# Attention over paged keys and values: keys gathered transposed, values by indirect gathers, and one subtraction moved to the end of GpSimd's step

**Profile.** How to read it: one execution, slowest core, us unless ns; L and a number is a source line. 1 busy time by engine, 2 the same in 40 slices (tenths; PEclk the granted TensorE clock), 3 DMA queues, 4 the chain that set the end, 5 groups by cost and what they waited for, 6 DMA issues and landing times.

```text
span 1271.4 us, 32257 instructions
## 1 busy us (share of the span) xinstructions
PE 1225.2 (96%) x7192; PEld 1058.8 (83%) x7192; DVE 863.7 (68%) x2134; ACT 740.4 (58%) x2002; POOL 729.4 (57%) x863
## 2 busy tenths in 40 slices
PE   5987999999999999999999999999999999999987
PEld 3666888888888888888888888888888888888765
DVE  5454766676776667777666777666667766676656
ACT  3323666666666666666666666666666666666522
POOL 3565666555556655555665555666555566555425
PEclk9997999999999999999999999999999999999999
DMA  7875333333333333333332333333333333333102
GB/s 263 281 267 190 121 118 120 124 97 105 119 119 119 123 108 97 117 119 119 121 120 94 111 119 119 119 124 104 99 119 119 119 122 112 96 116 119 35 17 100
DMA packets 97434, 156.57 MB, mean 123 GB/s; under 512 B 21881, under 2 KB 54778, under 8 KB 96386
## 3 DMA queue, kind: packets, MB, share of 16 engines
q1 hardware_dynamic: 97122, 156.12, 37.2%
q10 hardware_dynamic: 288, 0.19, 0.0%
HBM read 145.71 MB, written 10.51 MB: 123 GB/s over the span
## 4 chain that ended last, share of the span: by engine, by line
PE 88%; DVE 2%; issue 1%; ACT 1%; POOL 1%; DVEq 0%; ACTq 0%; POOLq 0%
PE slot L860 18%; PE ring L829 11%; PE slot L159 7%; PE slot L161 7%; PE slot L160 7%; PE o_bank L159 6%; PE o_bank L160 6%; PE o_bank L161 6%; PE wo_bank L159 5%; PE wo_bank L160 5%; PE wo_bank L161 5%; PE ring L903 2%; PE ring L911 2%; PE ring L787 1%; PE slot L942 1%
## 5 line engine op out<-in xcount | busy, mean ns | idle before, releaser
L1138 POOL TENSOR_SCALAR prob<-prob,rsum 128x640 f32<-128x640 f32 x256 | 200.3, 803 | 356.4 <-DVE rsum L1271 356.4
L991 ACT CAST pt_hi<-ring 128x512 fp32r<-128x512 f32 x320 | 187.7, 588 | 205.0 <-PE ring L829 205.0
L1186 DVE TENSOR_TENSOR pt_lo<-ring,pt_hi 128x512 fp32r<-128x512 f32 x320 | 220.3, 688 | 76.2 <-ACT pt_hi L991 70.4
L1048 ACT ACTIVATE prob<-score,nbias,rms 128x640 f32<-128x640 f32 x256 | 236.3, 923 | 25.3 <-DVE nbias L1265 25.1
L1261 DVE CUSTOM_DVE_ANT_0 score<-slot,mask 128x640 f32<-128x640 f32 x256 | 208.6, 815 | 2.9 <-PE slot L860 2.9
L829 PE MATMUL ring<-ident,prob 128*128 128x128 f32 x1280 | 191.1, 272 | 0.0
L829 PEld LDWEIGHTS ring<-ident,prob 128*128 128x128 f32 x1280 | 156.7, 140 | 35.1
L159 PE MATMUL slot<-w_hi,x1ts 128*128 (+1 forms) x512 | 179.6, 351 | 3.1 <-PEq L187 3.1
L161 PE MATMUL slot<-w_hi,x1ts 128*128 (+1 forms) x512 | 174.3, 340 | 0.0
L160 PE MATMUL slot<-w_lo,x1ts 128*128 (+1 forms) x512 | 173.1, 338 | 0.0
L1114 POOL TENSOR_TENSOR qk_rot<-qk_cos,qk_sin 128x640 f32<-128x640 f32 x64 | 99.9, 1562 | 85.3 <-DVE qk_sin L1229 85.3
(11 more groups left out here) (172 smaller groups left out, 2536.6 us busy)
## 6 DMA issues: line engine op xcount, KB each, us to landing
kv<-in_kv SPq DMA_DIRECT2D x1024, 32.0 KB, 1.6
x1ts<-x1t_scratch SPq DMA_DIRECT2D x64, 512.0 KB, 3.2
mask<-mask_scratch SPq DMA_DIRECT2D x64, 320.0 KB, 4.3
raw<-in_weights SPq DMA_DIRECT2D x63, 320.0 KB, 3.9
rope<-rope_scratch SPq DMA_DIRECT2D x64, 256.0 KB, 4.1
wc<-in_adapter_w SPq DMA_DIRECT2D x8, 1024.0 KB, 5.9
x1t_scratch<-x1t SPq DMA_DIRECT2D x8, 512.0 KB, 5.3
raw_a<-in_weights SPq DMA_DIRECT2D x9, 320.0 KB, 6.1
```

The lines of the kernel that those rows point to most:

```text
L991: nc.scalar.copy(pt_hi[u][:, :], ring[kt % 2][:, :]).then_inc(ev[f"pt_hi_out{kt}"], 1)
L1048: nc.scalar.activation(prob[i0][:, h, :], score[h % 2][:, :], ACT.Exp, bias=nbias[:, h:h + 1], scale=rms[i0][:, h:h + 1], accum_out=psum_r ...
L1138: last = nc.gpsimd.tensor_scalar(prob[i0][:, h, :], prob[i0][:, h, :], rsum[:, h:h + 1], 1.0, ALU.mult, ALU.mult)
L1186: nc.vector.tensor_tensor(pt_lo[u][:, :], ring[kt % 2][:, :], pt_hi[u][:, :].bitcast(F32), ALU.subtract).then_inc(ev[f"pt_lo_out{kt}"], 1)
```

**Timings so far.**

- time, median of 3 (lowest to highest): 1274.34 us (1273.03 to 1276.78)
- profiled execution: its time, its span: 1273.27 us, 1271.4 us
- granted TensorE clock, mean over the span: 0.992
- TensorE matmuls busy: 1225.2 us, 96%
- VectorE busy: 863.7 us, 68%
- ScalarE busy: 740.4 us, 58%
- POOL busy: 729.4 us, 57%
- data moved: 156.57 MB, 123 GB/s

**Task.**

```python
B, S, HID, D, HQ, HK, PAGES, PSIZE, NPP = 8, 128, 512, 128, 32, 8, 64, 32, 16
q, k, v = x1 @ Wq.T, x1 @ Wk.T, x1 @ Wv.T          # by heads of D = 128
q, k = rope(rmsnorm(q)), rope(rmsnorm(k))
L = NPP * PSIZE                                     # 512 cached tokens
kc = k_cache[block_table].reshape(B, L, HK, D)      # k_cache: PAGES, PSIZE, HK, D
vc = v_cache[block_table].reshape(B, L, HK, D)
k_all, v_all = concatenate([kc, k], 1), concatenate([vc, v], 1)
scores = einsum('bqhd,bkhd->bhqk', q, repeat(k_all, 4)) * D ** -0.5
scores = where(valid, scores, -1e30)
o = einsum('bhqk,bkhd->bqhd', softmax(scores), repeat(v_all, 4))
y = o.reshape(B, S, HQ * D) @ Wo.T
```

**Patch.** The host hands over the keys with each page transposed (`k_pages`), the values as rows (`v_rows`), and the page of each row of a step. SP loads the transposed pages straight into `kraw`, where a page is 128 partitions by 32 elements; TensorE's four transposes of the keys go, and ScalarE and VectorE split the keys from `kraw`. POOL gathers the values with four indirect DMAs a step, two steps ahead, at row numbers that VectorE makes in the first layer; the first two steps' values are gathered there too. SP's loads of a step stand in another order. `w_lo` moves in POOL's step from before the scaling of the probabilities to the end, behind the split of the values; TensorE's waits for it are as they were.

```diff
@@ -170,11 +170,19 @@
 
     def load():
         for j, page in enumerate(pages, first):
-            sp.dma_start(kv[PSIZE * (j % PPT):PSIZE * (j % PPT + 1), j // PPT, :],
-                         t["kv"][bass.ds(hk, 1), bass.ds(page, 1)].rearrange("a b t n -> (a b t) n")
-                         ).then_inc(s_kv, 16)
+            sp.dma_start(kraw[:, PSIZE * j:PSIZE * (j + 1)],
+                         t["k_pages"][bass.ds(hk, 1), bass.ds(page, 1)].rearrange("a b d n -> (a b d) n")
+                         ).then_inc(s_k, 16)
 
     return load
+
+
+def gather_values(nc, t, rows, vraw, s_v):
+
+
+    for c in range(CT):
+        nc.gpsimd.indirect_dma_start(vraw[:, c, :], None, t["v_rows"],
+                                     bass.IndirectOffsetOnAxis(rows[:, c:c + 1], 0)).then_inc(s_v, 16)
 
 
 def first_layer(nc, sem_ctx, s_spare, t, shared, scratch):
...
@@ -503,6 +515,13 @@
                             last = nc.gpsimd.tensor_tensor(table[:, k, j], factor[:, k, j],
                                                            wave[:, bass.ds(b, 1), :].to_broadcast([128, 2, half]), ALU.mult)
                     last.then_inc(ev["rope_out"], 1)
+                if st.fixed and 2 <= st.value < 4:
+
+                    if st.value == 2:
+                        pool.wait_ge(s_rows_out, 1)
+                    nc.gpsimd.tensor_copy(shared.rows[p][:, :], shared.row_table[:, p * CT:(p + 1) * CT]).then_inc(s_rows_out, 1)
+                    pool.wait_ge(s_rows_out, st.value)
+                    gather_values(nc, t, shared.rows[p], shared.vraw[p], shared.s_v[p])
                 if st.fixed and st.value == B + 1:
 
                     pool.wait_ge(ev["rope_out"], st.past(-2))
...
@@ -581,6 +600,18 @@
                 last.then_inc(s_factor, 1)
 
             angles()
+            dve.wait_ge(s_pages, 16)
+            chain(nc.vector.tensor_copy(row_f[:, :], page_i[:, :]))
+            chain(nc.vector.tensor_scalar(quarter[:, :], tok[:, :], float(PSIZE), None, ALU.is_ge))
+            for g in range(2, PPT):
+                chain(nc.vector.scalar_tensor_tensor(out=quarter[:, :], in0=tok[:, :], scalar=float(g * PSIZE), in1=quarter[:, :],
+                                                     op0=ALU.is_ge, op1=ALU.add))
+            chain(nc.vector.tensor_scalar(row_f[:, :], row_f[:, :], quarter[:, :], float(PSIZE), ALU.subtract, ALU.mult))
+            chain(nc.vector.tensor_scalar(row_f[:, :], row_f[:, :], tok[:, :], None, ALU.add))
+            for hk in range(HK):
+                last = nc.vector.tensor_scalar(shared.row_table[:, hk * B * CT:(hk + 1) * B * CT], row_f[:, :],
+                                               float(hk * PAGES * PSIZE), None, ALU.add)
+            last.then_inc(s_rows_out, 1)
             for c in range(2, CH):
                 dve.wait_ge(s_w0_hi, c + 1)
                 at = slice(c * L0COLS, (c + 1) * L0COLS)
...
@@ -729,30 +761,29 @@
                     sp.wait_ge(ev["proj"], st.past())
                     st.hold()
                     sp.dma_start(x1t[p][:, :].bitcast(F32), flat(x1t_dram[bass.ds(b, 1)])).then_inc(s_x1t[p], 16)
-                if st.has(1, CHUNKS - AHEAD):
-
-                    chunk = st.number(lambda v: v + 1 + AHEAD)
-                    sp.wait_ge(ev["w_lo_out"], st.past(-1))
-                    st.hold()
-                    sp.dma_start(raw[q][:, :], flat(t["weights"][bass.ds(chunk, 1)])).then_inc(s_raw[q], 16)
                 if st.has(0, STEPS) and st.has(2, STEPS):
                     sp.wait_ge(ev["q_parts"], st.past())
                     sp.wait_ge(ev["k_parts"], st.past())
                     st.hold()
                     sp.dma_start(rope[p][:, :], flat(rope_dram[bass.ds(b, 1)])).then_inc(s_rope[p], 16)
+                if st.has(1, CHUNKS - AHEAD):
+
+                    chunk = st.number(lambda v: v + 1 + AHEAD)
+                    sp.wait_ge(ev["w_lo_out"], st.past(-1))
+                    st.hold()
+                    sp.dma_start(raw[q][:, :], flat(t["weights"][bass.ds(chunk, 1)])).then_inc(s_raw[q], 16)
+                if st.has(-1, STEPS) and st.has(1, STEPS):
+                    b = st.number(lambda v: (v + 1) & (B - 1))
+                    hk = st.number(lambda v: (v + 1) >> 3 & (HK - 1))
+                    load = load_pages(nc, sp, t, shared, b, hk, kraw[q], s_k[q])
+                    sp.wait_ge(ev["kc_lo"], st.past(-1))
+                    st.hold()
+                    load()
                 if st.has(0, STEPS) and st.has(1, STEPS):
                     b = st.number(lambda v: (v + 1) & (B - 1))
                     sp.wait_ge(ev["mx3"], st.past(-1))
                     st.hold()
                     sp.dma_start(mask[q][:, :], flat(mask_dram[bass.ds(b, 1)]).partition_broadcast(128)).then_inc(s_mask[q], 16)
-                if st.has(0, STEPS) and st.has(2, STEPS):
-                    b = st.number(lambda v: (v + 2) & (B - 1))
-                    hk = st.number(lambda v: (v + 2) >> 3 & (HK - 1))
-                    load = load_pages(nc, sp, t, shared, b, hk, kv[p], s_kv[p])
-                    sp.wait_ge(ev["kc_put"], st.past())
-                    sp.wait_ge(ev["v_out"], st.past())
-                    st.hold()
-                    load()
 
             run_steps(sp, FIRST, LOOP0, LOOP1, END, body, s_spare)
 
...
@@ -820,8 +851,8 @@
 
                     if kt >= 2:
                         pe.wait_ge(ev[f"pt_lo_out{kt - 2}"], st.past(-1))
-                    elif st.has(0, STEPS):
-                        pe.wait_ge(ev["kn_lo" if kt else "kc_lo"], st.past())
+                    elif kt and st.has(0, STEPS):
+                        pe.wait_ge(ev["kn_lo"], st.past())
                     else:
                         pe.wait_ge(ev[f"pt_lo_out{4 - kt}"], st.past(-2))
                     bank = ring[kt % 2]
...
@@ -904,12 +935,6 @@
                     last.then_inc(ev["q_put"], 1)
                 if st.has(-1, STEPS):
                     values_product(KT - 2)
-                if st.has(1, STEPS):
-                    pe.wait_ge(s_kv[st.parity(1)], st.loads(1, NPP))
-                    pe.wait_ge(ev["pt_lo_out4"], st.past(-1))
-                    for c in range(CT):
-                        last = nc.tensor.transpose(ring[0][:, c * 128:(c + 1) * 128], kv[i1][:, c, 0:D], ident[:, :])
-                    last.then_inc(ev["kc_put"], 1)
                 if st.has(-1, STEPS):
                     values_product(KT - 1)
                 if last_started:
...
@@ -1000,8 +1025,9 @@
                     attn_hi(0)
                     attn_hi(1)
                 if st.has(0, STEPS):
-                    act.wait_ge(ev["kc_put"], st.past())
-                    nc.scalar.copy(kt_hi[:, 0:L], ring[0][:, :]).then_inc(ev["kc_hi"], 1)
+                    act.wait_ge(s_k[st.parity()], st.loads(0, NPP))
+                    act.wait_ge(ev["s_put3"], st.past(-1))
+                    nc.scalar.copy(kt_hi[:, 0:L], kraw[i0][:, :]).then_inc(ev["kc_hi"], 1)
                 if st.has(0, CHUNKS - AHEAD):
 
                     act.wait_ge(s_raw[st.parity()], st.loads())
...
@@ -1119,13 +1145,14 @@
                     nc.gpsimd.tensor_scalar(rms[i1][:, :], ssum[:, :], 1.0 / D, NORM_EPS, ALU.mult, ALU.add).then_inc(ev["ms"], 1)
                     pool.wait_ge(ev["ms"], st.past(1))
                     nc.gpsimd.tensor_tensor(rms[i1][:, :], rms[i1][:, :], half_neg[:, :], ALU.pow).then_inc(ev["rms_out"], 1)
-                if st.has(0, CHUNKS - AHEAD):
-                    pool.wait_ge(ev["w_hi_out"], st.past())
-                    at = st.number(lambda v: ((v + AHEAD) >> 3 & 1) * WCOLS + ((v + AHEAD) & (B - 1)) * WC)
-                    nc.gpsimd.tensor_tensor(w_lo[:, bass.ds(at, WC)], raw[i0][:, :],
-                                            w_hi[:, bass.ds(at, WC)].bitcast(F32), ALU.subtract).then_inc(ev["w_lo_out"], 1)
-                elif st.fixed and 0 <= st.value < STEPS:
-                    pool.sem_inc(ev["w_lo_out"], 1)
+                if st.has(0, STEPS) and st.has(2, STEPS):
+
+                    at = st.number(lambda v: (v + 2) * CT)
+                    nc.gpsimd.tensor_copy(rows[i0][:, :], row_table[:, bass.ds(at, CT)]).then_inc(ev["rows_out"], 1)
+                    pool.wait_ge(ev["rows_out"], st.past())
+                    pool.wait_ge(ev["v_out"], st.past())
+                    st.hold()
+                    gather_values(nc, t, rows[i0], vraw[i0], s_v[i0])
                 if st.has(0, STEPS):
 
                     for h in heads:
...
@@ -1140,17 +1167,24 @@
                     last.then_inc(ev["norm"], 1)
                 if st.has(1, STEPS):
 
-                    pool.wait_ge(s_kv[st.parity(1)], st.loads(1, NPP))
+                    pool.wait_ge(s_v[st.parity(1)], st.loads(1, CT))
                     pool.wait_ge(ev["pv4"], st.past(-1))
                     pool.wait_ge(ev["vn_out"], st.past(1))
                     st.hold()
```

(65 more changed lines are left out.)

**Predicted.** TensorE, busy 96% of the span, was taken to bound the attention steps. Wait and clock together cost 9.6 us in each of 62 steps, 595 us: 1274 + 595 + 2 = 1871, predicted as 1870 us, range 1720 to 1970.

**Outcome.** Change in run time: +50.0%.

| | before | changed |
|---|---|---|
| time, median | 1274.10 us | 1912.35 us |
| lowest to highest | 1273.03 to 1276.78 us | 1912.12 to 1912.77 us |
| TensorE matmuls busy | 1225.2 us, 96% | 1366.7 us, 72% |
| POOL busy | 729.4 us, 57% | 1016.0 us, 53% |
| granted TensorE clock, mean | 0.992 | 0.825 |

The ratio is 1.5005, with a 95% interval of 1.4979 to 1.5031: 638 us slower. TensorE has fewer matmuls (6936 for 7192) and is yet busy for 141 us more: while the granted clock is low, each takes longer.

What follows compares the result with a forecast made beforehand.

Steps and rivals of the forecast that it cites:

- The wait: At TensorE's projections of the next step: they wait for w_lo, now behind POOL's value split, 7.1 us more a step.
- The clock: TensorE's work after the idle gap: 5 us of work at half the clock, 2.5 us lost in each step.
- The removed key transposes: Four key transposes a step off TensorE: 0.6 us a step, just ahead of the wait for w_lo, gaining nothing.
- The gathers: On POOL: its idle 5.51 us and the 1.57 us w_lo vacates take them up to 1.8 us each.
- The first layer: A few extra operations in the first layer, worth about 2 us in all.

**Why the prediction was right, and where its terms missed.**

**The main cause.** The changed kernel is slower because `w_lo` of a step is now computed last in POOL's step, and TensorE's projections, the first work of its next step, wait for it. With nothing but this move made in the kernel before, the time went from 1274 to 1880 us; with `w_lo` put back in the changed kernel it went from 1912 to 1291 us. The rest of the change is worth 16 us to the slower side where `w_lo` is put back, and 33 us on top of the late `w_lo`. The prediction named this wait and forecast 1870 us; it came out at 1912 us, ratio 1.5005 (1.4979 to 1.5031).

A step of TensorE, from one new key's transpose to the next, took 17.17 us before and 27.31 us in the changed kernel, leaving out the first and the last steps: 10.1 us more, which is the wait and the clock below.

**The wait, forecast at 7.1 us a step, was 7.7.** The forecast took the durations of the kernel before and moved `w_lo` behind the split of the values (its own figures add up to 7.0). In the changed kernel the projections begin 8.00 us after the scaling of the probabilities, where they began 0.31 us after it. Two things were left out. From the end of `w_lo` (1014.66) to the first matmul (1015.06) there are 0.4 us. And the scaling of the four heads grew from 3.13 to 3.56 us: it runs beside VectorE's `kt_lo` (the low part of the keys), which now has both its inputs in SBUF and takes 1.03 us where it took 0.68 reading one from PSUM. With only `w_lo` moved, and `kt_lo` still reading PSUM beside the scaling, one head's scaling stayed at 803 ns; in the changed kernel it is 905 on average. The first three still take 0.8 us, and the fourth, during which `kt_lo` runs, takes 1.2. These are the groups of the two kernels between 400 and 1100 us (count | busy, mean ns of one | idle before), the kernel with only `w_lo` moved first:

```profile
L1131 POOL TENSOR_SCALAR prob<-prob,rsum 128x640 f32<-128x640 f32 x104 | 81.2, 803 | 184.8 <-DVE rsum L1271 184.8
```

```profile
L1165 POOL TENSOR_SCALAR prob<-prob,rsum 128x640 f32<-128x640 f32 x104 | 92.6, 905 | 30.8 <-DVE rsum L1305 30.8
L1238 DVE TENSOR_TENSOR kt_lo<-kraw,kt_hi 128x512 fp32r<-128x512 f32 x26 | 26.9, 1033 | 0.0
```

The Trainium skill, page "SBUF — State Buffer", section "SBUF: two separate sides", says that a VectorE operation with two SBUF inputs and a GpSimd operation that reads SBUF exclude each other on a shared pair of ports; both slow-downs, 0.68 to 1.03 us and 0.8 to 1.2 us, agree with that.

**The clock, forecast at 2.5 us a step, was 2.4 to 2.5.** The forecast read from the first layer that the granted clock stands at 0.50 after an emptier stretch and stays there through 4 us of full work. In the changed kernel it fell to 0.50 within TensorE's idle 7.9 us and came back 5 us after the work began, so the first twelve projections took 5.28 us in place of 2.78. With TensorE given 7.15 us of transposes of no use in that gap, and the projections beginning just as late, the clock's mean was 0.989 and the time 1766 us: 146 us of the 638 are the clock's, 2.4 us in each of 62 steps. The Trainium skill, page "TensorE: Matmul & The Clock Gate", section "What's actually happening", describes the low clock as the default that activity lifts; the trace agrees: 0.50, which is 1.2 GHz, in the idle gap, and 1.00 again behind the work. The cost isn't the same for every gap: with `w_lo` ahead of the split of the values the gap was 5.4 us, and the first matmul of each of the projections' products took 458 ns on average against 482.

**The removed key transposes, forecast at 0.6 us a step that gain nothing here: right that they gain nothing, but they are worth 0.4.** They stood just ahead of the new wait. TensorE's idle time is 7.9 us in the changed kernel and 7.0 us where only `w_lo` is moved and the transposes still run. Of these 0.9 us the slower scaling makes 0.4, and nearly all the rest is the work of the transposes turned into idle time. The forecast divided their busy time, 27.5 us, by 46 steps. But that counts the last of each four to its end, and the next matmul starts before it. These rows of the kernel before (start us, duration us, instruction) show it:

```profile
604.11 0.60 PE L911 MATMUL ring<-ident,kv 128*128 128x128 f32 x4
604.47 0.48 PE L159 MATMUL o_bank<-pt_hi,v_hi 128*128 128x512 f32 x1
```

The four delay the next matmul by 0.36 us. Where the transposes are gone and TensorE waits for nothing, its step is 16.75 us, 0.42 less than the 17.17 before.

**The gathers, forecast to fit into POOL's idle time if each took up to 1.8 us: right in the changed kernel.** Each takes 0.94 to 1.11 us of POOL, and the four with the copy of their row numbers and its wait 5.9 us. In the changed kernel's long step POOL still waits 1.1 to 1.3 us for the row sums behind them. In the step of 17 us, with `w_lo` put back, that wait is gone, and TensorE waits for POOL's scaling now and then (18.3 us in all between 200 and 1150 us).

**The first layer, forecast at 2 us, was about 7.** The first transpose of a new key starts at 123.9 us in the changed kernel and at 116.9 us before. The size was missed, and it is a small term; where in the first layer it arises was not looked for. The sum comes out: this transpose recurs every 27.03 us in place of 17.02 (63 intervals, 123.9 to 1826.6 us and 116.9 to 1189.1 us), so 630 us, and 7 more ahead.

**Where the gain of the transposes would have gone even without the late w_lo.** With `w_lo` put back the kernel should have gained some 26 us from TensorE's lighter step (0.42 us in each of 62; the forecast had 37) and was 1.5% slower (1.0112 to 1.0179). That POOL is full was my explanation, and it fell: with `w_lo` put back and half of the gathers left out it stayed at 1287 us. The trace points to SP, which issues the loads. Its queue takes 8.84 us to issue 16 pages and about 6 us ahead of them, in which it reads their numbers into registers, and with the other loads a step of it is 17.42 us on average (795.36 to 813.07 and on to 830.19 us), more than TensorE's 16.75. It is 17.42 us with all gathers and with half of them, and no wait of SP shows in either.

TensorE's steps fit this. With half of the gathers left out, the early steps, up to some 300 us, took 16.75 us each, while pages were there ahead of time; from then on they took 17.4 us on average, SP's pace, and ScalarE waited for the pages in 53 steps of about 55, 195.5 us in all between 200 and 1150 us. With all gathers one step of TensorE took 21.3 us, and the five steps behind it took 16.75 us again, until it had caught up with SP.

The kernel before was already close to this. SP's step was 17.24 us on average (601.66 to 618.57 and on to 636.13 us) beside 17.17 us on TensorE, but the pages were loaded two steps ahead: a step's first page load went out 26 us ahead of its key transpose in the sixth step and still 21 us ahead in the last but one. Now the pages are loaded one step ahead, and SP's step is 0.2 us longer. That the keys' loads are what takes the gain is read from these traces and not isolated: loading them two steps ahead, or in fewer DMAs, wasn't tried.

**What to carry to other kernels.**

Before moving an operation within an engine's program, look for everyone who waits for it and ask at which point of their step; an operation with slack in one place can be the last thing that another engine's first instruction needs. A long gap on TensorE can cost more than its length, since part of the work behind it runs at half the clock: here 7.7 us of wait cost 10. What an engine's instructions are worth is read from the start of the next one, and not from their busy time. Taking work from the engine that bounds a loop pays only down to the next bound, and a queue that only issues DMAs can be that one, as the traces suggest here.

**What the runs showed of the hardware beyond what was expected.**

- Transposes of 128 by 128 in a row start 0.11 us apart, and the record of one lasts 0.27 us: four key transposes took 0.60 us, and 64 of the identity 7.15 us. The number of transposes for the gap had been reckoned from 0.15 us each (27.5 us for 184), which holds for groups of four alone.
- An idle gap of 2.7 us in each step, behind 5.4 us of work that served only to keep TensorE busy, lowered the clock in some steps and not in others: in 31 of 55 the first twelve matmuls of the projections took 4.0 to 4.5 us, and in the others 2.9. With a gap of 1.0 us behind 7.15 us of such work they took 2.9 us in all 55.
- SP issues 16 page loads in 8.70 us at 32 KB each and in 8.84 us at 16 KB each, so halving a load's size did not shorten its issue.
- An indirect gather of 128 rows of 512 bytes takes POOL about 1.25 us from one to the next, and the first of four starts 0.85 us after the end of the copy that writes its row numbers.
